# Routing tokens to experts through an inverse list in place of scattered rows

## What was changed

The normalised rows are stored once, in node order, two tiles per transfer. When all logits are there, the experts of all 49 tiles are chosen at once, and every (node, choice) pair gets a slot number, split in an expert tile and a lane. For each tile and choice two one-hot matrices are made, one over lanes (times the pair's name) and one over expert tiles; TensorE sums their products over all pairs into a list of 128 lanes by 105 expert tiles that holds the name of the pair in each slot, or zero. The expert stage reads rows and gates by indirect gathers of GpSimd with that list; the gate goes through a small DRAM array. The row scatters, the zeroing of tails and SyncE's loads in the expert stage are gone. The transfers of the remaining expert weights are issued later in the stage. Buffers, semaphore names and the old functions (shown above) are cut from the diff.

```diff
-REGION = 50 * P
-RB = 7
+PAIRS = 2 * NT
+LEFT = 40
+HOT_RING = 10
...
-        xs_d = dram("expert_in", [NE * REGION + P, TW], F32)
+        xn_d = dram("normalised", [NT * P + 1, C], F32)
+        gate_d = dram("gates", [PAIRS * P + 1, 1], F32)
...
+            xn_rows = xn_d[1:NT * P + 1, :].rearrange("(t p) c -> p t c", p=P)
+            acc_tiles = acc.rearrange("p (t c) -> p t c", c=TW)
+
+            def store_rows(t, n):
+                sp.wait_ge(S("xn2_ready"), t + n)
+                sp.dma_start(xn_rows[:, t:t + n, :], acc_tiles[:, t:t + n, 0:C]).then_inc(S("xn_out" if t < LEFT else "xn_left"), 16)
+
...
+                if i % 2 == 1 and i >= 3:
+                    store_rows(i - 3, 2)
+                q, r = divmod(i - LEFT, 2)
+                if r == 0 and 0 <= q < 4:
                     width = LATE * 4 * F // 4
                     part = slice((NE - LATE) * 4 * F + q * width, (NE - LATE) * 4 * F + (q + 1) * width)
                     sp.dma_start(w13_sb[:, part], w13[:, part]).then_inc(S("w13_in"), 16)
...
+            store_rows(NT - 3, 2)
+            store_rows(NT - 1, 1)
+            for e in range(W2_EARLY):
+                weights(e)
...
+            sp.dma_start(gate_d[1:PAIRS * P + 1, :].rearrange("(q p) o -> q (p o)", p=P), gate_t[0:PAIRS, :]).then_inc(S("gates_out"), 16)
...
-            mm(psum[7][:, 0:NE], ones[:, :], running[(NB2 - 1) % 2][:, :], start=True, stop=True).then_inc(S("totals_done"), 1)
+            pe.wait_ge(S("counts_ready"), after("counts_ready", 1))
+            mm(psum[6][:, 0:NE], ones[:, :], lane_count[:, :], start=True, stop=True)
+            mm(psum[6][:, NE:2 * NE], before[:, :], lane_count[:, :], start=True, stop=True).then_inc(S("counts_added"), 1)
+            pe.wait_ge(S("tiles_counted"), after("tiles_counted", 1))
+            nc.tensor.transpose(psum[6][0:1, 2 * NE:2 * NE + P], et_lane[:, 0:1], ident[:, :]).then_inc(S("experts_turned"), 1)
+            for t in range(NT):
+                n = LAST_LANES if t == NFULL else P
+                r = t % HOT_RING
+                pe.wait_ge(S("hot_by_vector"), after("hot_by_vector", t + 1))
+                pe.wait_ge(S("hot_by_pool"), after("hot_by_pool", t + 1))
+                for k in range(2):
+                    last = mm(psum[5][:, 0:MT], lane_hot[r][0:n, k * P:(k + 1) * P], tile_hot[r][0:n, k * MT:(k + 1) * MT],
+                              start=(t == 0 and k == 0), stop=(t == NT - 1 and k == 1))
+                last.then_inc(S("hot_used"), 1)
+            pe.wait_ge(S("gates_ready"), after("gates_ready", 1))
+            nc.tensor.transpose(psum[6][0:PAIRS, C:C + P], gate[:, :], ident[:, :]).then_inc(S("gates_turned"), 1)
 
...
+            a(below[:, :], below[:, :], ACT.Exp).then_inc(S("exps_ready"), 1)
+            act.wait_ge(S("gates_turned"), after("gates_turned", 1))
+            a(gate_t[0:PAIRS, :], psum[6][0:PAIRS, C:C + P], ACT.Copy).then_inc(S("gates_lifted"), 1)
 
...
+            def choose():
+
+                dve.wait_ge(S("logits_done"), after("logits_done", NT))
+                dve.wait_ge(S("xn_out"), after("xn_out", 16 * (LEFT // 2)))
                 for k, (of, of3) in enumerate(((L, L3), (masked2, M3))):
-                    most = top[:, k * RB:(k + 1) * RB]
+                    most = top[:, k * NT:(k + 1) * NT]
                     step(v.tensor_reduce(most, of3, AX.X, ALU.max))
                     step(v.tensor_tensor(H3, of3, bc(most), ALU.is_equal))
                     step(v.tensor_tensor(H3, H3, N3, ALU.mult))
...
+            def count():
+
+                step(v.tensor_tensor_scan(ranks[:, :], chosen[:, :], chosen[:, :], 0.0, ALU.add, ALU.max))
+                step(v.tensor_copy(lane_ends[:, 1:NE + 1], Q3[:, :, PAIRS - 1]))
+                v.tensor_tensor(lane_count[:, :], lane_ends[:, 1:NE + 1], lane_ends[:, 0:NE], ALU.subtract).then_inc(S("counts_ready"), 1)
+                v.tensor_tensor(below[:, 0:NT * NE].rearrange("p (t e) -> p t e", e=NE), L3, bc(top[:, 0:NT]), ALU.subtract)
+                v.tensor_tensor(below[:, NT * NE:NT * NE + NT], top[:, NT:2 * NT], top[:, 0:NT], ALU.subtract)\
+                    .then_inc(S("exponents_ready"), 1)
+                dve.wait_ge(S("counts_added"), after("counts_added", 1))
+                step(v.tensor_scalar(etile_i[:, :], psum[6][:, 0:NE], float(P - 1), None, ALU.add))
+                step(v.tensor_scalar(etile_i[:, :], etile_i[:, :], 7, None, ALU.logical_shift_right))
+                step(v.tensor_copy(etile[:, :], etile_i[:, :]))
+                step(v.tensor_tensor_scan(eend[:, :], ones[:, 0:NE], etile[:, :], 0.0, ALU.mult, ALU.add))
+                step(v.tensor_tensor(estart[:, :], eend[:, :], etile[:, :], ALU.subtract))
+                o(v.tensor_scalar(passed[:, :], eend[:, :], float(NT * P + 1), spare[:, :], ALU.add, ALU.is_le))
+                step(v.scalar_tensor_tensor(offset[:, :], estart[:, :], float(P), psum[6][:, NE:2 * NE], ALU.mult, ALU.add))
+                step(v.scalar_tensor_tensor(offset[:, :], offset[:, :], -1.0, lane_ends[:, 0:NE], ALU.add, ALU.subtract))
+                v.tensor_reduce(et_lane[:, :], passed[:, :], AX.X, ALU.add).then_inc(S("tiles_counted"), 1)
+                step(v.tensor_tensor(Q3, Q3, offset.unsqueeze(2).to_broadcast([P, NE, PAIRS]), ALU.add))
...
-                o(v.scalar_tensor_tensor(den2[:, :], zsum[:, :], 1e-9, E[:, RB * NE:RB * NE + RB], ALU.mult, ALU.add))
...
+                o(v.tensor_scalar(place_i[:, 0:PAIRS], pos_i[:, :], P - 1, None, ALU.bitwise_and))
+                step(v.tensor_scalar(place_i[:, PAIRS:2 * PAIRS], pos_i[:, :], 7, None, ALU.logical_shift_right))
+                v.tensor_copy(place[:, :], place_i[:, :]).then_inc(S("places_ready"), 1)
+                dve.wait_ge(S("places_ready"), after("places_ready", 1))
+
+            def one_hots(t):
+
+                r = t % HOT_RING
+                if t >= HOT_RING:
+                    dve.wait_ge(S("hot_used"), after("hot_used", t - HOT_RING + 1))
+                for k in range(2):
+                    q = k * NT + t
+                    last = v.tensor_scalar(lane_hot[r][:, k * P:(k + 1) * P], iota[:, :], lane_of[:, q:q + 1], token[:, q:q + 1],
+                                           ALU.is_equal, ALU.mult)
+                    if k == 0:
+                        v.tensor_scalar(tile_hot[r][:, 0:MT], iota[:, 0:MT], tile_of_pair[:, q:q + 1], None, ALU.is_equal)
+                last.then_inc(S("hot_by_vector"), 1)
+
+            def gates():
+
+                dve.wait_ge(S("exps_ready"), after("exps_ready", 1))
+                step(v.tensor_reduce(zsum[:, :], below[:, 0:NT * NE].rearrange("p (t e) -> p t e", e=NE), AX.X, ALU.add))
...
                 step(v.tensor_scalar(den2[:, :], den2[:, :], 1.0, None, ALU.add))
...
-                dve.wait_ge(S("v_steps"), o.n)
-                v.tensor_tensor(gate2[:, t], acc3[:, t, C + 1], E[:, RB * NE:RB * NE + RB], ALU.mult).then_inc(S("gates_ready"), 1)
...
+            def sources():
+
+                dve.wait_ge(S("hot_used"), after("hot_used", NT))
+                names = psum[5][:, 0:MT]
+                v.tensor_copy(value_i[:, 0:MT], names)
+                step(v.tensor_scalar(twice[:, :], names, NT * P + 0.5, -float(NT * P), ALU.is_ge, ALU.mult))
+                v.tensor_tensor(from_i[:, 0:MT], names, twice[:, :], ALU.add).then_inc(S("sources_ready"), 1)
+                dve.wait_ge(S("sources_ready"), after("sources_ready", 1))
+                step(v.tensor_scalar(empty[:, :], from_i[:, 0:MT], 0.0, spare[:, :], ALU.is_equal, ALU.mult))
+                step(v.scalar_tensor_tensor(row_i[:, 0:MT], from_i[:, 0:MT], -1.0, empty[:, :], ALU.add, ALU.add))
+
+            for i in range(NT + 1):
...
+        def route_pool(pool):
+            pool.iota(token_i[:, :], pattern=[[P, PAIRS]], base=1, channel_multiplier=1)
+            pool.iota(spare_i[:, :], pattern=[[P, 1]], base=NT * P + 1, channel_multiplier=1).then_inc(S("names_ready"), 1)
+            pool.wait_ge(S("places_ready"), after("places_ready", 1))
+            for t in range(NT):
+                r = t % HOT_RING
+                if t >= HOT_RING:
+                    pool.wait_ge(S("hot_used"), after("hot_used", t - HOT_RING + 1))
+                nc.gpsimd.tensor_scalar(tile_hot[r][:, MT:2 * MT], iota[:, 0:MT], place[:, PAIRS + NT + t:PAIRS + NT + t + 1], None,
+                                        ALU.is_equal).then_inc(S("hot_by_pool"), 1)
+            pool.wait_ge(S("xn_out"), after("xn_out", 16 * (LEFT // 2)))
+            pool.wait_ge(S("xn_left"), after("xn_left", 16 * len(range(LEFT, NT, 2))))
+            pool.wait_ge(S("sources_ready"), after("sources_ready", 1))
+            expert_rows(pool, 0)
+
+        def expert_rows(pool, i):
+            if i > 1:
+                pool.wait_ge(S("xs_turned"), after("xs_turned", i - 1))
```

(138 more changed lines are left out.)

141 lines of the change are left out of this document (30 added, 111 removed).

## The program it belongs to

```python
xn = _layernorm(x)
x = x + gnn(xn, src, dst) + mix(xn)
flat = _layernorm(x)
logits = flat @ router_w.T
probs = softmax(logits)
topk_probs, topk_idx = top_k(probs, 2)
topk_probs = topk_probs / (sum(topk_probs) + 1e-09)
gates = einsum('nk,nke->ne', topk_probs, one_hot(topk_idx, 8))
h = silu(einsum('nc,ehc->neh', flat, w1)) * einsum('nc,ehc->neh', flat, w3)
y = einsum('neh,ech->nec', h, w2)
x = x + einsum('ne,nec->nc', gates, y)
```

## Where the time went without the edit

| | before |
|---|---|
| time, median of 3 | 2761.16 us |
| time of the profiled execution | 2760.14 us |
| its span | 2758.4 us |
| TensorE busy | 2254.9 us (82%) |
| VectorE busy | 1798.2 us (65%) |
| ScalarE busy | 1282.6 us (46%) |
| GpSimd busy | 1132.9 us (41%) |
| data moved | 245.62 MB |
| mean granted TensorE clock | 0.858 |

### One profiled run, no edit

The page is one execution under the profiler, slowest core; times in us unless marked ns, Lnnn a source line. Parts: engine busy times, 40 slices in busy tenths (PEclk is TensorE's granted clock), DMA queues, the critical chain, the costliest instruction groups (busy, mean ns, idle before and its releaser), DMA issues.

```text
span 2758.4 us, 47065 instructions
## 1 busy us (share of the span) xinstructions
PE 2254.9 (82%) x12468; PEld 1855.9 (67%) x12485; DVE 1798.2 (65%) x6067; ACT 1282.6 (46%) x3812; POOL 1132.9 (41%) x1159
## 2 busy tenths in 40 slices
PE   4789848878878788778888888441999999999998
PEld 2566636556656556666656665431999999999997
DVE  8677747777777677777777777653555555555553
ACT  7666645555555555555555555441222222222222
POOL 0000056666666666666666663355122222221112
PEclk8899957887888887778888878555999999999999
DMA  2344224444443344433334335563122222222221
GB/s 81 108 122 138 97 81 110 107 109 111 112 107 107 103 114 110 110 109 107 109 109 113 105 99 53 177 208 134 30 35 36 35 36 35 34 36 36 36 36 28
DMA packets 148308, 245.62 MB, mean 89 GB/s; under 512 B 27873, under 2 KB 107618, under 8 KB 147286
## 3 DMA queue, kind: packets, MB, share of 16 engines
q0 software_dynamic: 62352, 142.72, 22.6%
q1 hardware_dynamic: 85702, 99.93, 12.2%
HBM read 182.39 MB, written 60.15 MB: 88 GB/s over the span
## 4 chain that ended last, share of the span: by engine, by line
PE 53%; issue 16%; DVE 16%; another core or an unknown queue 7%; DVEq 4%; ACT 3%; DMA 1%; POOL 1%; SPq 0%; ACTq 0%; POOLq 0%
PE psum L1703 19%; PE psum L1189 10%; PE psum L1736 10%; DVE arena L1288 3%; PE psum L515 3%; DVEq L1307 3%; PE psum L1180 2%; PE psum L1197 2%; PE psum L494 1%; DVE arena L1332 1%; DVE arena L1299 1%; DVE arena L1362 1%; ACT arena L586 1%; DVE arena L1271 1%
## 5 line engine op out<-in xcount | busy, mean ns | idle before, releaser
L1140 POOL DMA_INDIRECT arena<-table,arena x878 | 847.1, 965 | 508.1 <-issue 233.1
L1189 PE MATMUL psum<-arena 128*128 128x257 f32 x1756 | 667.4, 502 | 236.0 <-issue 115.3
L1189 PEld LDWEIGHTS psum<-arena 128*128 128x128 f32 x1756 | 354.5, 235 | 449.3 <-issue 349.6
L1288 DVE SCALAR_TENSOR_TENSOR arena<-arena,psum 128x257 f32 x878 | 421.2, 480 | 245.8 <-remote 147.8
L1703 PE MATMUL psum<-arena 128*128 128x128 f32 x4620 | 551.6, 275 | 0.6 <-ACT arena L1758 0.6
L1703 PEld LDWEIGHTS psum<-arena 128*128 128x128 f32 x4620 | 542.0, 192 | 6.7 <-issue 0.9
L1840 POOL DMA_INDIRECT out<-arena x105 | 163.2, 1555 | 666.6 <-ACT arena L1765 617.0
L1216 ACT ACTIVATE arena<-arena 128x128 f32<-128x128 bf16 x880 | 280.9, 390 | 114.5 <-DVE arena L1302 78.0
L1736 PE MATMUL psum<-arena 128*128 x1260 | 290.5, 379 | 0.8 <-ACT arena L1765 0.8
L1229 ACT ACTIVATE arena<-arena 128x128 f32<-128x128 bf16 x880 | 281.2, 391 | 7.1
L1180 PEld LDWEIGHTS psum<-arena 128*128 128x128 f32 x1760 | 257.6, 218 | 26.6 <-issue 20.4
(11 more groups left out here) (338 smaller groups left out, 3008.8 us busy)
## 6 DMA issues: line engine op xcount, KB each, us to landing
mix_inputs<-arena SPq DMA_DIRECT2D x147, 128.0 KB
arena<-table,arena POOLq DMA_INDIRECT x878
arena<-expert_in SPq DMA_DIRECT2D x105, 129.0 KB
arena<-in_x SPq DMA_DIRECT2D x98, 128.0 KB
arena<-mix_inputs SPq DMA_DIRECT2D x49, 256.0 KB
arena<-in_w SPq DMA_DIRECT2D x6, 1364.0 KB
out<-arena SPq DMA_DIRECT2D x50, 128.0 KB
table<-arena SPq DMA_DIRECT2D x49, 129.0 KB
```

What stands on the lines that cost most here:

```text
L1140: pool.indirect_dma_start(rows_in[j][:, q * TW:(q + 1) * TW], None, table_d[:, :], bass.IndirectOffsetOnAxis(ap=col_all[:, t:t + 1], axis=0))\
L1189: mm(psum[4 + q][:, 0:C + 1], weight[b][:, q * P:(q + 1) * P], rows_in[g][:, q * TW:q * TW + C + 1], start=True, stop=True).then_inc(S("pr ...
L1288: v.scalar_tensor_tensor(here, here, alpha[(j - 5) % RING][:, q:q + 1], psum[4 + q][:, 0:C + 1], ALU.mult, ALU.add).then_inc(S("acc_done"), 1)
```

## Timing with the edit

| | before | after |
|---|---|---|
| time, median of 4 | 2762.39 us | 2692.47 us |
| span of the profiled execution | 2758.4 us | 2690.1 us |
| TensorE busy | 2254.9 us | 2279.7 us |
| VectorE busy | 1798.2 us | 1771.5 us |
| GpSimd busy | 1132.9 us | 1283.9 us |

A forecast was written before the change was run, and what follows sets the result against it. It took the route stage's chain of waits, some 201 us, as what the change shortens: 88 plus 4, 16, 52 and 6 us sum to 166, first products 35 us earlier, hence 2727 us, range 2705 to 2758.

The forecast's parts named there:

- the tile loop: Route stage, normalisation and router products: 1.8 us a tile, 88 us, plus 4 until the last logits.
- the one-hot part: Route stage, after the choices: one-hots on VectorE, their products on TensorE, 1.07 us a tile, 52 us.
- Choosing and counting for all tiles in one piece: Route stage, behind the tile loop: some 20 operations on 392 to 784 elements and some short ones, 16 us.
- The end of the list, the first gather and the first turned tile: End of the route stage, ahead of the first expert products: last list, first gather and turn, 6 us.
- The expert loop keeps its pace: Expert loop: GpSimd's three indirect transfers, about 1.0 + 1.55 + 1.0 us, fit in TensorE's 7.74 us a tile.
- The strongest way to a slower kernel: Route stage: half-clock one-hots 83 us, tile loop 113 us; sum 222 us, time 2782 us; slower 0.12.
- what was removed: Route stage: 98 row scatters of 993 ns with 12.9 MB, small choices per batch, the stage's long end.
- Loading the last expert weights late: Tile loop, rival W set after the result: weights loaded there cost; moved, loop some 125 us; no chance given.
- The stops for choices between tiles: Tile loop, rival V set after the result: choices and table loads cost; without scatters above 135 us; no chance given.

## Afterwards

### Why the prediction was right in direction and half in size

**Main cause.** The change made the kernel 70 us faster because the loop over the 49 node tiles, which normalises the tiles and makes the router's products, no longer runs beside bursts of row scatters, and no longer stops after every seven tiles to choose experts: it fell from 148.7 to 71.0 us. With only the scatters of the old kernel moved behind the loop, the loop took 103.2 us, so 45.5 us were theirs; on the chip of that run the old loop itself was nearer to 141 us (with the late expert weights moved it took 141.2), which would make it 38. In the trace of that run each of the six stops for choices costs two tiles of 6.6 and 3.0 us in place of 1.1 each, 44 us in all, of which the new loop gives some back in waits for its loads. The 32.2 us that are left, by subtraction, belong to these stops, the table changes of ScalarE and whatever else changed in the loop; no run took these alone. The two shares depend on the order in which they are taken: 98 unused scatters put into the new kernel took its loop from 71.0 to 152.4 us, all the way back, without any choices in it.

**The step that failed first: the tile loop was priced at 1.8 us a tile, 92 us with its end.** It took 71.0 us, or 1.45 us a tile. The forecast put VectorE at 1.3 to 1.5 us a tile and rounded up for 19 MB of loads and stores, which is 216 GB/s over 88 us; the old loop had moved 195 GB/s in one stretch of 10 us. The new loop moved 268 to 297 GB/s in the five stretches of 10 us from 1740 to 1790 us. Its tiles followed at 1.1 to 1.2 us where no load was waited for, with TensorE busy for 10 of 10 us at half clock, an engine that the forecast had no term for in this loop; VectorE's 41 instructions in 10 us, at five a tile, also come to 1.2 us and not to 1.3 to 1.5. The step was too dear by 21 us.

**The second: the one-hot part was priced at 1.07 us a tile, 52 us.** It took 35.1 us (1818.1 to 1853.2), 0.71 us a tile. VectorE was busy throughout and TensorE waited for it; GpSimd, as busy, was done 0.8 us sooner, and which of the two holds the other back was not taken apart. The forecast had TensorE as the limit, at 0.93 us. Its price came from mean durations, and these overlap: VectorE's 128-wide one-hots last 331 ns each, yet three pieces fit in 0.71 us, and TensorE made 70 instructions in 12 us at full clock, 0.17 us each, where their mean is 313 ns. The step was too dear by 17 us. The Trainium skill (Trainium Kernel Development and Optimization, section Performance Expectations) calls matmul busy time a bad metric for how close a kernel is to roofline, because matmuls are pipelined. The trace agrees, with 0.17 us between instructions against 313 ns of mean duration.

**Right.** Choosing and counting for all tiles in one piece: 16 us forecast, 17.2 measured (1800.9 to 1818.1). The end of the list, the first gather and the first turned tile: 6 against 7.4. The expert loop keeps its pace with three indirect transfers a tile on GpSimd: 829.1 us before, 829.5 after, with GpSimd's transfers at 1.63, 0.98 and 0.95 us. Summed, the new route stage took 131 us where 166 were forecast, against 201 before. The strongest way to a slower kernel was TensorE staying at half clock in the one-hot part. It did not: the granted clock was 0.71 from 1822 to 1828 us and 1.00 after it.

**A wrong idea of what was removed.** The forecast counted the scatters as work of GpSimd and as traffic. Its sum priced only the new stage, so this did not move the number, but neither is what they cost. With the 98 unused scatters added, the new kernel's loop was 152.4 us; with 64 in place of 1032 bytes a row it was still 143.0 us, with 16 in place of 128 rows 147.5 us, and with GpSimd made busy by writes but without transfers 71.1 us. The old chain of waits had three pieces of 11 to 13 us in the loop, released by a queue that it could not name, and the forecast did not ask what made them.

**Rivals that fell.** Loading the last expert weights late, as the new kernel does, did not change the time alone (2723.04 against 2724.25 us). The stops for choices between tiles are not all of it: with the scatters alone moved out of the old loop all of them were still there, and the loop was 45.5 us shorter.

**Open.** By what path a burst of indirect transfers delays the hand-over of finished work to other engines was not shown: every scatter that did harm also ran GpSimd's own part of the transfer and sent its signals of completion, and no run varied these. Nor was it shown whether gathers in bursts do the same. In the second stage GpSimd issues gathers mostly in rows of eight, 1.2 to 1.3 us apart, and the changed kernel's trace of 300 to 1700 us has waits like those of the old loop (waiting engine and line, then "remote" for a release that the profile can't place, then total us, times, longest us):

```profile
DVE arena L1297 <- remote: 155.0, 66, 4.1
```

No run took those gathers away, so this is a place to look and not a finding.

### What to carry to other kernels

Look beside which loops GpSimd issues indirect transfers back to back, and price them by what the other engines' hand-overs take there, not by GpSimd's busy time or by bytes. Here a scatter in a burst of 14 cost the loop 0.83 us and a single one, after every second tile, 0.1 to 0.24 us; making them fewer, single, or moving them behind the loop is worth more than making them smaller. Moving them has its own price: the old kernel with its scatters behind the loop took 2785.63 us against 2724.25, as the expert stage then waits for them. And take the pace of pipelined engines from the starts of a busy stretch (instructions per microsecond), not from mean durations.

### What the runs showed of the hardware

Within a burst, even a VectorE step that waits only for VectorE's step before it started late. From the timeline of the kernel before, at the end of its route stage, with 17 scatters sent back to back since 1870.5 us:

```profile
1891.10 0.17 DVE L1640 TENSOR_SCALAR arena<-psum 128x8 int32<-128x8 f32 x1 [1.24 <-issue]
1898.86 0.17 DVE L1641 TENSOR_SCALAR arena<-arena 128x8 int32<-128x8 int32 x1 [7.59 <-remote]
1900.26 0.17 DVE L1642 CAST arena<-arena 128x8 f32<-128x8 int32 x1 [1.23 <-DVE arena L1641]
```

and the same three steps in the run with the scatters moved behind the loop, just as the first of them starts (1814.3 us):

```profile
1814.00 0.16 DVE L1636 TENSOR_SCALAR arena<-psum 128x8 int32<-128x8 f32 x1
1814.19 0.17 DVE L1637 TENSOR_SCALAR arena<-arena 128x8 int32<-128x8 int32 x1
...
1814.40 0.17 DVE L1638 CAST arena<-arena 128x8 f32<-128x8 int32 x1
```

The gaps are 7.59 and 1.23 us in a burst and 0.03 to 0.04 us without one; in the second run they stay so up to the fifth scatter. The Trainium skill (SBUF — State Buffer, section SBUF: two separate sides) states that on the engine side only the port pair that GpSimd shares with VectorE causes contention, and that PE and ACT never wait on anyone. Here ScalarE's copies out of PSUM began 2.3 to 3.7 us late beside a burst, and 0.04 us behind the transposes beside GpSimd's own writes (busy for 9.45 of 10 us, 1720 to 1730 us). As those copies wait for a release by TensorE, the traces show late hand-overs; that a port is behind them is not shown.
